# Another order of the matmul groups in a step, and an earlier first norm on ScalarE and GpSimd

## The edit

It reorders the calls of a step; no instruction's operands change, and none is added or dropped. On TensorE turn_attention moves ahead of score_columns, project_o ahead of weigh, feed_key and feed_gate ahead of score_rows, and feed_value is issued in two halves of four matmuls, one before and one after turn_maxima. On ScalarE take_attention_t moves ahead of exp, and norm1 ahead of take_kk and take_r. On VectorE take_o moves ahead of take_attention. On GpSimd the scales of the first norm move ahead of square, and the bias is added a step earlier, at the end (`add_bias(c)` in place of `add_bias(o)`).

```diff
@@ tensor @@
-            def rows_by(dst, lhs, name, ready):
-                for i in range(2):
+            def rows_by(dst, lhs, name, ready, halves=range(2)):
+                for i in halves:
...
-                mm.then_inc(ready, 1)
+                if halves[-1] == 1:
+                    mm.then_inc(ready, 1)
...
-            def feed_value(n):
-                pe.wait_ge(kact_ready, n + 1)
-                pe.wait_ge(r_taken, n + 1)
-                rows_by(bank_b, k_act, "wvv", vv_ready)
+            def feed_value(n, half):
+                if half == 0:
+                    pe.wait_ge(kact_ready, n + 1)
+                    pe.wait_ge(r_taken, n + 1)
+                rows_by(bank_b, k_act, "wvv", vv_ready, (half,))
...
-                if attends:
-                    score_columns(c)
                 if finishes:
...
                     turn_attention(o)
+                if attends:
+                    score_columns(c)
                 if projects:
                     key(p)
+                if finishes:
+                    project_o(o)
                 if attends:
...
                     weigh(c)
-                if finishes:
-                    project_o(o)
-                if ranks:
-                    score_rows(r)
                 if feeds:
                     feed_key(n)
                     feed_gate(n)
+                if ranks:
+                    score_rows(r)
                 if projects:
...
                     value(p)
+                if feeds:
+                    feed_value(n, 0)
                 if ranks:
                     turn_maxima(r)
                 if feeds:
-                    feed_value(n)
+                    feed_value(n, 1)
@@ scalar @@
+                if finishes:
+                    take_attention_t(o)
                 if attends:
                     exp(c)
-                if finishes:
-                    take_attention_t(o)
...
+                if finishes:
+                    norm1(o)
                 if feeds:
                     take_kk(n)
                     take_r(n)
-                if finishes:
-                    norm1(o)
@@ vector @@
+                if finishes:
+                    take_o(o)
                 if attends:
                     take_attention(c, 0)
                     take_attention(c, 1)
-                if finishes:
-                    take_o(o)
@@ gpsimd @@
                 if finishes:
-                    if o == 0:
-                        pool.wait_ge(rest_loaded, N_REST_DMAS * DMA)
-                    add_bias(o)
+                    scales(mean_var, var_eps, rstd, shift, ln1_step, ln1_ready, x1_ready, o)
                 if feeds:
                     square(n)
-                if finishes:
-                    scales(mean_var, var_eps, rstd, shift, ln1_step, ln1_ready, x1_ready, o)
+                if attends:
+                    if c == 0:
+                        pool.wait_ge(rest_loaded, N_REST_DMAS * DMA)
+                    add_bias(c)
```

## What the kernel has to compute

```python
def proj(W, b):                       # 16 heads of width 16
    y = jnp.einsum('nse,fe->nsf', x, W) + b
    return y.reshape(n, s, h, d).transpose(0, 2, 1, 3)
Q, K, V = proj(Wq, bq), proj(Wk, bk), proj(Wv, bv)
scores = jnp.einsum('nqhd,nkhd->nhqk', Q, K) * scale
attn = jax.nn.softmax(scores, axis=-1)
out = jnp.einsum('nhql,nlhd->nqhd', attn, V).reshape(n, s, e)
x = _layernorm(x + jnp.einsum('nse,fe->nsf', out, Wo) + bo)
# feed-forward, x_prev: x of the token before, zeros ahead of the first
xr = mu_r * x + (1.0 - mu_r) * x_prev
xk = mu_k * x + (1.0 - mu_k) * x_prev
r = jax.nn.sigmoid(jnp.einsum('btc,dc->btd', xr, W_r))
k_act = jnp.square(jax.nn.relu(jnp.einsum('btc,dc->btd', xk, W_k)))
x = _layernorm(x + r * jnp.einsum('btc,dc->btd', k_act, W_v))
```

## Where the time went without the edit

| what | value |
| --- | --- |
| time, median of 2 runs | 733.49 us (732.61 to 734.37) |
| profiled execution, its own time | 735.21 us |
| its span in the profile | 733.4 us |
| TensorE matmul (PE) busy | 653.1 us, 89% |
| TensorE weight load (PEld) busy | 548.9 us, 75% |
| VectorE (DVE), ScalarE (ACT), GpSimd (POOL) busy | 55%, 36%, 36% |
| mean granted TensorE clock | 0.936 of full speed |
| chain that ended last | PE 75%, issue 10%, SPq 5%, POOL 3%, DMA 3% |
| DMA queue of kind "instruction", q8 | 113 packets, 1.85 MB |

### Profiler output for the unedited kernel

One profiled execution on the slowest core, in us unless ns is written; L12 is line 12 of the kernel. 1 busy time (PEld: TensorE's weight loads), 2 busy tenths in 40 slices (PEclk: granted clock), 3 DMA queues, 4 the chain that ended last, 5 costly groups with the idle time before them and its releaser, 6 DMA issues.

```text
span 733.4 us, 32580 instructions
## 1 busy us (share of the span) xinstructions
PE 653.1 (89%) x14368; PEld 548.9 (75%) x14368; DVE 401.9 (55%) x876; ACT 262.2 (36%) x482; POOL 266.8 (36%) x395
## 2 busy tenths in 40 slices
PE   4687998898999989999999999999999989987853
PEld 3576787787878868878788787787887878776642
DVE  2334564566656636666566564665665646555442
ACT  1222432343444413444444242344442434333321
POOL 0002232443444414434444243344443434343431
PEclk9889999999999979999999998999999999889987
DMA  8543533444343424444434344444344444421001
GB/s 222 131 87 74 116 80 59 101 102 102 95 101 78 102 48 104 98 103 100 103 75 103 78 91 85 98 98 102 76 104 85 92 78 102 90 57 27 25 17 29
DMA packets 199596, 64.51 MB, mean 88 GB/s; under 512 B 144160, under 2 KB 186656, under 8 KB 199456
## 3 DMA queue, kind: packets, MB, share of 16 engines
q1 hardware_dynamic: 199136, 61.39, 39.1%
q10 hardware_dynamic: 320, 1.05, 0.5%
HBM read 27.27 MB, written 16.78 MB: 60 GB/s over the span
## 4 chain that ended last, share of the span: by engine, by line
PE 75%; issue 10%; SPq 5%; POOL 3%; DMA 3%; DVE 2%; ACT 1%; POOLq 0%; ACTq 0%
PE bank_a L277 14%; PE bank_b L270 14%; PE s_ps L319 13%; PE bank_c L270 10%; PE s_ps L349 8%; PE bank_b L277 7%; PE bank_a L270 6%; PE bank_c L290 4%; SPq L191 2%; SPq L211 2%; DMA qp<-max_t 2%; DMA bv_row<-bv 1%; POOL xb L638 1%; POOL rstd L647 1%; DVE stats L548 1%
## 5 line engine op out<-in xcount | busy, mean ns | idle before, releaser
L672 POOL TENSOR_TENSOR k_act<-k_relu 128x512 f32<-128x512 f32 x32 | 33.2, 1039 | 257.7 <-ACT k_relu L467 257.7
L638 POOL TENSOR_TENSOR xb<-xrow,bo_row 128x512 f32<-128x512 f32 x32 | 95.2, 2975 | 36.7 <-DMA xrow<-x_tok 36.7
L467 ACT ACTIVATE k_relu<-bank_a 128x512 f32<-128x512 f32 x32 | 19.1, 597 | 226.3 <-PE bank_a L277 226.3
L349 PEld LDWEIGHTS s_ps<-vp,probs 64*64 64x64 f32 x4096 | 68.3, 139 | 33.1 <-issue 32.8
L349 PE MATMUL s_ps<-vp,probs 64*64 64x17 f32 x4096 | 72.9, 211 | 20.8 <-issue 17.8
L270 PE MATMUL bank_c<-wo_sb,attn_t 128*128 128x256 f32 x256 | 83.9, 482 | 4.6 <-issue 3.9
L533 DVE TENSOR_REDUCE maxima<-s_ps 128x32 f32<-128x2048 f32 x32 | 73.1, 2283 | 13.6 <-PE s_ps L319 13.5
L277 PE MATMUL bank_a<-xk,wkk_sb 128*128 128x256 f32 x256 | 69.1, 415 | 8.6 <-DVE xk L571 7.0
L519 DVE TENSOR_TENSOR v_sb<-bank_a,bv_row 128x512 f32<-128x512 f32 x32 | 22.1, 690 | 94.2 <-PE bank_a L270 87.2
L442 ACT ACTIVATE probs<-s_ps 128x2048 f32<-128x2048 f32 x32 | 60.2, 1881 | 37.1 <-PE s_ps L319 37.1
L277 PE MATMUL bank_a<-xt,wqk_by_parity 128*128 128x256 f32 x256 | 62.4, 388 | 11.5 <-DVE b_col L604 9.0
(11 more groups left out here) (63 smaller groups left out, 965.0 us busy)
## 6 DMA issues: line engine op xcount, KB each, us to landing
xt<-x_t SPq DMA_DIRECT2D x32, 256.0 KB
q_raw<-full SPq DMA_DIRECT2D x128, 64.0 KB
k_raw<-full SPq DMA_DIRECT2D x128, 64.0 KB
v_dram<-v_sb SPq DMA_DIRECT2D x32, 256.0 KB
vp<-v_dram SPq DMA_DIRECT2D x256, 32.0 KB, 2.8
xrow<-x_tok SPq DMA_DIRECT2D x32, 256.0 KB
y_out<-y SPq DMA_DIRECT2D x32, 256.0 KB
qp<-max_t SPq DMA_DIRECT2D x64, 8.0 KB
```

The lines of the kernel that those rows point to most:

```text
L349: mm = nc.tensor.matmul(s_ps[b * SIDE:(b + 1) * SIDE, first:first + WIDE], probs[keys, u % TILES, u // TILES * 2 + b, :], vp[a % 2][keys, ...
L467: nc.scalar.activation(flat(k_relu), bank_a[:, :], ACT.Relu).then_inc(kk_taken, 1)
L638: nc.gpsimd.tensor_tensor(xb[:, :, :], xrow[a % 2][:, :, :], bias, ALU.add).then_inc(xb_ready, 1)
L672: nc.gpsimd.tensor_tensor(k_act[:, :, :], k_relu[:, :, :], k_relu[:, :, :], ALU.mult).then_inc(kact_ready, 1)
```

## On the chip

Run time went down by 4.9%.

The change makes the kernel faster: 696.46 us, the median of 11 runs (690.61 to 704.45), against 731.22 us, the median of 10 runs of before (727.09 to 734.93). The ratio is 0.951, with a 95% interval of 0.947 to 0.955. The profiled execution took 691.84 us, less than nine of the 11 runs; its span is 690.0 us, where before's was 733.4 us. Before's profiled execution, of 735.21 us, is longer than all ten of its runs, so the two traces lie further apart (43.4 us) than the medians (34.8 us).

A forecast was written before the change was run, and what follows sets the result against it. The prediction took TensorE to set the pace, with 2.2 us a step over 32 steps, some 70 us, lost to stops and low clock; two thirds back, 46 us, gave 733 - 46 = 687 us. Predicted 686 us, range 662 to 716.

The forecast's parts named there:

- TensorE bounds the kernel, and no work is saved: Whole span: TensorE's matmuls are busy for 89% and set the pace; the change removes no matmul.
- The stops are a supply of instructions that runs out where passes crowd, and room between the passes lets it catch up: TensorE's passes of 128 small matmuls: instructions are used up faster than they come; dense groups between let supply catch up.
- Fewer stops mean fewer clock drops: TensorE's steps: granted clock 0.52 in the step with a stop, 1.00 without; fewer stops, fewer drops.
- The distance between the passes, all alike: TensorE: two dense groups between score_columns and PV, two between PV and score_rows, over three before the next score_columns.
- The size: 70 us of stops and low clock, two thirds of which come back: TensorE's 32 full steps: some 70 us is stops and low clock; two thirds back is 46 us, 733 to 687.
- The 2.2 us a step: TensorE, PV to PV: mean of two steps, 20.99 us, against 18.79 without a stop; spread over 32 full steps.
- two hand-picked steps: PV at 381.78 to 400.57, 18.79 us, back to back; then to 423.75, 23.18 us, with a 1.72 us stop.
- The norm, the maxima and the bias stay hidden: First norm, maxima and bias: moved off close calls and should stay hidden; no size given.
- the 1.9 us named: PV's wait on exp, which ended 0.33 us ahead of PV: the change gives it some 1.9 us more slack.
- The way to the other side: the number of instructions or the traffic sets the stops, and they only move: Stops move to other passes, each with its clock drop; time stays near 730 us; chance of within 2% 0.12.

## Review

### Why the prediction was right in its direction, in part in its mechanism, and 10 us off in its size

The prediction was 686 us in a range of 662 to 716 us, and faster by over 2% with a chance of 0.85. The kernel takes 696.46 us against 731.22 us, ratio 0.951.

**The main cause.** TensorE sets the pace, and its program reaches it in blocks of 256 instructions, each brought by one packet while the block ahead of it is worked off. Every long pause without a releaser, 19 in 100 to 600 us before (28.1 us from start to start), lies at such a block's end. In 13 of them, 20.5 us, the block held 3.1 to 5.1 us of work, but the packet with the next one started only 2.1 to 3.6 us after the block's first instruction, where the packets on time have a median of 1.2 us. The new order leaves three such stops, 2.1 us. The stops whose packet was on time did not fall: six, 7.6 us, before and eight, 8.5 us, after. With the pauses the time at the low clock fell, from 47.8 to 6.8 us in that stretch, and the mean step (from one start of query to the next) from 20.79 to 19.36 us, while the shortest step stayed at 18.7 us.

Four more kernels narrow it down. With all of the change but the first norm's new place the kernel took 695.08 us (0.954). With only feed_key moved between PV and score_rows in the old order it took 700.71 us (0.961). With one of the two groups there taken out of the new order it took 741.59 us (1.015), and late packets stood behind 32.7 us of its stops. With the old order and half the instructions in the two score passes (one weight load and one matmul of 128 columns in place of two of each, which takes half of the scores from the wrong weights), the cost of stops and low clock fell from 2.06 to 0.77 us a step.

Why a packet is late is not shown by a run of its own. The traces point to semaphore waits: 23 of before's 26 late packets started 0.7 to 1.6 us after TensorE's sequencer had passed one (the part that walks through the instruction list ahead of the engine: it passed a wait on exp at 400.15, and PV behind it started at 400.57), where a third of all moments lie so. Six of the 13 stops stand behind PV's wait on exp and three behind score_rows' wait on VectorE's attention; after the change it is one and two. The change puts project_o ahead of the first of these waits, and feed_key and feed_gate ahead of the second, so that the awaited engine has more time.

**TensorE bounds the kernel, and no work is saved.** Right: a step without a stop takes 18.70 us from PV to PV after, and took 18.79 us before.

**The stops are a supply of instructions that runs out where passes crowd, and room between the passes lets it catch up.** The first half is right, and it was only a reading then: all 19 stops lie at a block's end. The second half is where the mechanism was off. Passes that use a block up in 1.6 to 2.1 us are behind six of the 19 stops at most, and that kind did not get rarer; the room worked because the next packet was no longer late.

**Fewer stops mean fewer clock drops.** Right. All ten falls to the low level in 100 to 600 us of before began within 2.1 us of a stop of 0.99 us or more, and both of after's followed stops of 1.85 and 1.87 us; not every such stop was followed by one (four of before's, of 1.06 to 1.67 us, and one of after's, of 1.26 us, were not). The Trainium skill, in "TensorE: Matmul & The Clock Gate", in its part on the HAM clock gate, has the low clock as the default, which activity releases; by the falls behind stops, the traces agree.

**The distance between the passes, all alike.** This was too simple. The prediction credited the room before PV, before score_rows and before the next score_columns together. The room between PV and score_rows alone carries 3.9 of the 4.9%.

**The size: 70 us of stops and low clock, two thirds of which come back.** This is the term that was mis-sized; 731.22 - 696.46 = 34.8 us came, half of the 70. The 2.2 us a step came from two hand-picked steps and were spread over 32. The trace's mean is 2.06 us a step, and over the 26 intervals of the full pipeline that is 54 us; of it 26 x (20.79 - 19.36) = 37 us came back, which is the forecast share of two thirds. The rest of the profiled pair's 43.4 us lies after the last query (108.5 us before, 100.0 us after), less 2.3 us lost ahead of the sixth query. The medians show 8.6 us less than this pair, as before's traced execution (735.21 us) is longer than all its runs and after's (691.84 us) shorter than nine of its 11.

**The norm, the maxima and the bias stay hidden.** Right. Putting the norm back changed nothing (695.08 us). The slack of exp ahead of PV grew from 0.33 to 1.58 us, not by the 1.9 us named, since turn_attention, 0.5 us, left the stretch between score_columns and PV. The prediction gave this slack no price of its own; with the wait on exp ahead of six of the 13 late stops, it may be worth more than the spacing as such.

**The way to the other side: the number of instructions or the traffic sets the stops, and they only move.** Half of this is true. The number matters, as the run with half of it shows, but at the same number the new order took away nearly two thirds of the pauses (24.0 to 8.7 us of idle time). The small packets aren't the cause: without the loads of V after the first two slices, 72,416 packets instead of 199,136 on the main queue, the kernel took 728.75 us (0.994). The larger transfers stayed, and no run takes them away.

### What to carry to other kernels

Where a long row of small matmuls each loads its own weights, count instructions and not only busy time: 256 of them took about 2 us here (1.6 to 2.1), and in 100 to 600 us of none of the eight kernels did two packets start less than 3.38 us apart. Then look at when each packet starts. A block of 4 to 5 us of work ended in a stop here when its packet came 3 us into it, and that was most of the loss; such a packet came mostly about 1 us after a semaphore wait had been passed. So an order that lets the awaited engine finish before TensorE's sequencer gets to the wait can be worth more than the waits in the profile suggest: in 100 to 600 us of before no row shows TensorE idle for exp. Idle time without a releaser that falls every time on the same place in the instruction count, by 256, points to this, and the number of packets on the instruction queue says how many blocks there are. Fewer and wider instructions helped here as a better order did; and a stop costs more than itself, as the low clock that follows slows the dense work behind it.

### What the runs showed of the hardware that I had not expected

- An order can be worse than the crowded one: with one dense group between PV and score_rows in the new order the pauses in 100 to 600 us came to 37.4 us (31.8 + 3.4 + 2.2) against 24.0 us before the change, though two groups stood between score_columns and PV instead of one. Late packets stood behind 17 of its 23 stops. In the block from 330.43 the next packet started 3.76 us after the first instruction, and the pause came to 3.1 us.
- The packet with the next block isn't always asked for some 1.1 us after the current block begins. In before's block from 398.31 it started at 401.36, 1.21 us after TensorE's sequencer had passed the wait on exp (400.15); in the next block at 407.12, 1.07 us after the wait on VectorE's attention (406.05). So it seems that a wait near the head of a block also holds up the fetch of the next. No run took such a wait away, so this stays a reading; three of before's 26 late packets, and six of the 28 in the kernel with one group moved behind score_rows, it doesn't explain.
- The stop doesn't have to be long for the clock to fall: 0.99 us at 363.45 of before was followed by the low level from 363.57.
